# In a graph layer's scan, the last step of every fourth window takes its 128 table rows by single-row DMAs of SyncE instead of a GpSimd gather

**Trace summary.** One profiled execution on the slowest core, in us unless ns is written; L12 is line 12 of the kernel. 1 busy time (PEld: TensorE's weight loads), 2 busy tenths in 40 slices (PEclk: granted clock), 3 DMA queues, 4 the chain that ended last, 5 costly groups with the idle time before them and its releaser, 6 DMA issues.

```text
span 3218.6 us, 42466 instructions
## 1 busy us (share of the span) xinstructions
PE 1434.7 (45%) x7699; PEld 1189.4 (37%) x7699; DVE 2121.0 (66%) x5289; ACT 1517.2 (47%) x4761; POOL 1676.0 (52%) x1739
## 2 busy tenths in 40 slices
PE   5211111222222222222200000078599999999998
PEld 4111111111111111111100000067498888888898
DVE  6565555655555577777755555499677777767776
ACT  3344444444444477666644444433644443333343
POOL 6577777777777777777777777677100000000000
PEclk9555555555555555555555555599899999999999
DMA  7566666666666666666666666533200000000000
GB/s 212 166 231 225 227 222 230 220 231 224 223 224 223 220 225 223 223 223 224 217 212 216 214 212 213 188 62 57 82 6 7 8 8 8 8 8 7 14 8 10
DMA packets 177263, 479.76 MB, mean 149 GB/s; under 512 B 42481, under 2 KB 99899, under 8 KB 152073
## 3 DMA queue, kind: packets, MB, share of 16 engines
q1 hardware_dynamic: 112136, 358.07, 29.2%
q0 software_dynamic: 61536, 119.51, 15.9%
q10 hardware_dynamic: 3488, 0.86, 0.1%
HBM read 153.67 MB, written 324.64 MB: 149 GB/s over the span
## 4 chain that ended last, share of the span: by engine, by line
PE 31%; POOL 27%; issue 17%; DMA 13%; ACT 5%; DVE 5%; POOLq 0%; DVEq 0%; ACTq 0%; SPq 0%
POOL R L575 25%; PE bank L1086 17%; DMA R<-scratch_table,iw 12%; PE bank L1102 9%; PE bank L1037 3%; DVE AUX L1516 3%; ACT bank L678 2%; POOL R L556 1%; ACT bank L677 1%; DVE R L1384 1%; PE bank L1111 1%; DVE R L1381 0%; DMA scratch_table<-TB 0%; ACT L677 0%; ACT TB L777 0%
## 5 line engine op out<-in xcount | busy, mean ns | idle before, releaser
L575 POOL DMA_INDIRECT R<-scratch_table,iw x1568 | 1481.8, 945 | 477.8 <-issue 445.3
L1381 DVE SCALAR_TENSOR_TENSOR R<-R,AUX,bank 128x128 f32<-128x128 f32 x1568 | 538.5, 343 | 746.5 <-ACT bank L678 725.1
L677 ACT ACTIVATE bank<-R 128x128 f32<-128x128 f32 x1568 | 425.9, 272 | 849.7 <-DMA R<-scratch_table,iw 844.8
L1384 DVE SCALAR_TENSOR_TENSOR R<-R,AUX,bank 128x256 f32<-128x256 f32 x1568 | 743.9, 474 | 0.2 <-issue 0.2
L678 ACT ACTIVATE bank<-R 128x128 f32<-128x128 f32 x1568 | 552.3, 352 | 0.0
L938 PE MATMUL bank<-AUX 128*128 128x224 f32 (+2 forms) x588 | 234.2, 562 | 623.3 <-DVE CB L1399 385.4
L801 ACT ACTIVATE TB<-bank,bnb,bns 128x512 f32<-128x512 f32 (+1 forms) x416 | 289.3, 749 | 411.7 <-PE bank L1086 406.0
L938 PEld LDWEIGHTS bank<-AUX 128*128 128x128 f32 x588 | 160.8, 328 | 682.6 <-issue 435.3
L1647 DVE CAST TB_rounded<-TB 128x1024 fp32r<-128x1024 f32 (+1 forms) x208 | 138.0, 663 | 228.6 <-PE bank L1086 142.1
L1102 PE MATMUL bank<-R_rounded,TB_rounded 128*128 128x256 f32 x1568 | 268.8, 283 | 3.2 <-DVE X L1661 3.2
L1649 DVE TENSOR_TENSOR TB_rounded<-TB,TB_rounded 128x1024 fp32r<-128x1024 f32 (+1 forms) x208 | 242.1, 1164 | 7.1
(11 more groups left out here) (289 smaller groups left out, 2382.7 us busy)
## 6 DMA issues: line engine op xcount, KB each, us to landing
scratch_sums<-R SPq DMA_DIRECT2D x196, 1024.0 KB, 5.3
scratch_maxes<-R SPq DMA_DIRECT2D x196, 512.0 KB, 2.9
R<-scratch_table,iw POOLq DMA_INDIRECT x1568, 2.6
AUX<-scratch_xt SPq DMA_DIRECT2D x147, 128.0 KB
scratch_xt<-AUX SPq DMA_DIRECT2D x49, 128.0 KB
X<-in_x SPq DMA_DIRECT2D x3, 2048.0 KB, 18.1
out_y<-X SPq DMA_DIRECT2D x10, 512.0 KB
AUX<-in_L_ffn_W SPq DMA_DIRECT2D x4, 1024.0 KB, 9.2
```

The lines of the kernel that those rows point to most:

```text
L575: pool.indirect_dma_start(out=ring[:, u, 0:RW], out_offset=None, in_=tbl[:, :], in_offset=bass.IndirectOffsetOnAxis(ap=iw[:, u:u + 1], axi ...
L677: act.activation(pair[u % PR][:, 0:BF], ring[:, u, 0:BF], ACT.Copy)
L1381: v.scalar_tensor_tensor(out=stm[:, u, :], in0=stm[:, pv, :], scalar=neg[:, bass.ds(w * U + u, 1)], in1=pair[u % PR][:, 0:BF], op0=ALU.add ...
L1384: v.scalar_tensor_tensor(out=sts[:, u, :].rearrange("p (a b) -> p a b", a=2), in0=sts[:, pv, :].rearrange("p (a b) -> p a b", a=2), scalar ...
```

**Timings so far.**

| | us |
|---|---|
| median of 3 runs | 3221.36 (3220.51 to 3223.12) |
| the profiled execution, its own time | 3220.38 |
| its span in the profile | 3218.6 |
| GpSimd busy | 1676.0 (52%) |
| VectorE busy | 2121.0 (66%) |
| ScalarE busy | 1517.2 (47%) |
| TensorE matmuls busy | 1434.7 (45%) |
| chain that ended last, line 575 (gathers of the scan) | 25% of the span |
| chain that ended last, DMA of the gathered rows | 12% of the span |

**Computes.**

```python
x = x + gnn(xn, edge_index) + mix(xn[None])[0]
x = x + ffn(layernorm(x)[None])[0]

# gnn; N = 6250 nodes, E = 200000 edges, H = 8, B = 4, A = 3, F = 32; loops are added to src, dst
sym_w = dinv[src] * dinv[dst]
bases = node @ W_bases
comb = node @ W_comb + b_comb
msg = bases[src]
agg_sym = segment_sum(msg * sym_w[:, None], dst, num_segments=n)
agg_sum = segment_sum(msg, dst, num_segments=n)
agg_max = segment_max(msg, dst, num_segments=n)
h = einsum('nhk,nkf->nhf', weightings, aggregated).reshape(n, D) + conv_bias
```

**Modification.** The 98 windows are walked in bodies of four (6, 6, 6 and 5 of them), with the windows that are left over walked singly; GpSimd, ScalarE and SyncE get loops with bodies of four windows. In the last step of each body GpSimd issues no gather. In its place SyncE, in each of the body's eight half windows, reads 16 indices into registers and issues 16 DMAs of one row each (528 bytes) into a buffer `far`, which ScalarE reads in that step. The indices of these 23 steps are stored ahead to a DRAM scratch by four DMAs of single elements, before the table is stored, and 128 of them are loaded to one partition for each body. To free a semaphore, a step behind the scan waits on VectorE's own counter instead of one of its own, and the last of the 49 gathers behind the scan takes all 128 partitions.

```diff
--- before.py
+++ after.py
@@ -89,6 +89,16 @@
 
 
 RING2 = 2
+
+
+BODY = 4
+BODIES = tuple(n // BODY for n in (PAIRS, PAIRS, PAIRS, WIN - 3 * PASS))
+FAR_STEPS = sum(BODIES)
+PIECE = P // (2 * BODY)
+
+
+def far_before(ps):
+    return sum(BODIES[:ps])
 
 
 def done(n):
@@ -202,8 +212,11 @@
         o = U * (GS + ST)
         M, Mb, blockm, runw, runn = [R1[:, o + n * P:o + (n + 1) * P] for n in range(5)]
         m2, b_out, g_out = [R1[:, o + 5 * P + n * D:o + 5 * P + (n + 1) * D] for n in range(3)]
-        fix = R1[:, o + 5 * P + 3 * D:o + 5 * P + 3 * D + ST]
-        assert o + 5 * P + 3 * D + ST <= NT * D
+        o += 5 * P + 3 * D
+        fix = R1[:, o:o + ST]
+        far = R1[:, o + ST:o + ST + RW]
+        far_idx = R1[0:1, o + ST + RW:o + ST + RW + P].bitcast(I32)
+        assert o + ST + RW + P <= NT * D
         GR = 7
         got = AUX[:, 0:GR * ST].rearrange("p (u f) -> p u f", f=ST)
         prod = AUX[:, GR * ST:GR * ST + 2 * KC * D].rearrange("p (b k n) -> p b k n", b=2, k=KC)
@@ -283,6 +296,7 @@
 
         pairs_early, pairs_late = pair_slots((0, 6, 4, 5)), pair_slots((0, 6, 3, 7))
 
+        far_d = scratch["far"]
         tbl, xtd, Wd, e_d = scratch["tbl"], scratch["xtd"], (scratch["maxes"], scratch["sums"]), scratch["ends"]
         tbl_p = tbl.rearrange("(i p) f -> p i f", p=P)
         x_in = a["x"]
@@ -341,6 +355,8 @@
         indices_copied = sem("indices_copied")
         row_gathered = sems("row_gathered", U)
         row_weighted = sem("row_weighted")
+        far_rows_loaded = sem("far_rows_loaded")
+        far_indices_loaded = sem("far_indices_loaded")
         max_stepped = sem("max_stepped")
         sums_stepped = sem("sums_stepped")
         states_stored = sems("states_stored", 2)
@@ -387,7 +403,6 @@
 
         last_states_gathered = sems("last_states_gathered", GR)
         own_copied = sem("own_copied")
-        own_compared = sem("own_compared")
         weights_spread = sem("weights_spread")
         products_made = sem("products_made")
         h_summed = sem("h_summed")
@@ -470,13 +485,37 @@
             sp.dma_start(startsT[:, :], e_d[0:NT * P, :].rearrange("(i p) a -> i (p a)", p=P)).then_inc(starts_loaded, 16)
             sp.dma_start(Wd[0][P * T:P * T + 1, :], empty[:, 0:BF]).then_inc(ends_stored, 16)
             sp.dma_start(Wd[1][P * T:P * T + 1, :], empty[:, BF:ST]).then_inc(ends_stored, 16)
+            sp.wait_ge(runs_loaded, 16 * 7)
+            sp.wait_ge(padding_set, 5)
+            with nc.allow_non_contiguous_dma(reason="single indices of far steps"):
+                for ps in range(4):
+                    t0, s0, n = (ps * PASS + BODY) * U - 1, far_before(ps), BODIES[ps]
+                    sp.dma_start(far_d[s0 * P:(s0 + n) * P, :].rearrange("(s p) a -> p (s a)", p=P),
+                                 idx_all[:, t0:t0 + (n - 1) * BODY * U + 1:BODY * U]).then_inc(far_indices_loaded, 16)
             sp.wait_ge(table_made, 1)
             sp.dma_start(tbl_p, TB3).then_inc(table_stored, 16)
 
-            def window(w, loads=(None, None)):
+            def load_far_indices(s):
+                sp.dma_start(far_idx, far_d[bass.ds(s * P, P), :].rearrange("p a -> a p")).then_inc(far_indices_loaded, 16)
+
+            def load_far_rows(s, c):
+                if c == 0:
+                    sp.wait_ge(far_indices_loaded, s * 16 + 5 * 16)
+                    sp.sem_inc(waits_carried, 1)
+                _, nodes = nc.values_load_multi_w_load_instructions(far_idx[:, c * PIECE:(c + 1) * PIECE], engines=[mybir.EngineType.SP], min_val=0,
+                                                                    max_val=N - 1, skip_runtime_bounds_check_because="src holds node numbers, padding is 0")
+                for k, node_ in enumerate(nodes):
+                    p = c * PIECE + k
+                    sp.dma_start(far[p:p + 1, :], tbl[bass.ds(node_, 1), :]).then_inc(far_rows_loaded, 16)
+
+            def window(w, loads=(None, None), s=None, j=0):
 
 
                 for h in range(2):
+                    if s is not None:
+                        load_far_rows(s, 2 * j + h)
+                        if 2 * j + h == 2 * BODY - 1 and not (isinstance(s, int) and s == FAR_STEPS - 1):
+                            load_far_indices(s + 1)
                     if loads[h]:
                         load_tile(*loads[h])
                     sp.wait_ge(max_stepped, w * U + (h + 1) * HW + U)
@@ -496,17 +535,32 @@
             sp.wait_ge(bases_made, done(NT - 1))
             load_tile(0, 0, 0)
             load_tile(1, 1, 1)
+            sp.wait_ge(table_stored, 16)
+            sp.wait_ge(far_indices_loaded, 64)
+            load_far_indices(0)
             for ps in range(3):
                 n0 = ps * UNITS
                 for h in range(2):
                     load_tile(n0 + 2 + h, 2 + h, h)
-                with sp.Fori(0, PAIRS - 2) as i:
-                    window(i + ps * PASS, [(i * 2 + (n0 + 4 + h), i * 2 + (4 + h), h) for h in range(2)])
-                window(ps * PASS + PAIRS - 2, ((n0 + NT - 1, NT - 1, 0), None))
-
-                window(ps * PASS + PAIRS - 1, [(n0 + UNITS + h, h, h) if ps < 2 else None for h in range(2)])
+                with sp.Fori(0, BODIES[ps] - 1) as i:
+                    for j in range(BODY):
+                        window(i * BODY + (ps * PASS + j), [(i * (2 * BODY) + (n0 + 2 * j + 4 + h), i * (2 * BODY) + (2 * j + 4 + h), h) for h in range(2)],
+                               i + far_before(ps), j)
+                for j in range(BODY):
+                    k = PAIRS - BODY + j
+                    loads = [(n0 + 2 * k + 4 + h, 2 * k + 4 + h, h) for h in range(2)]
+                    if j == BODY - 2:
+                        loads[1] = None
+                    if j == BODY - 1:
+                        loads = [(n0 + UNITS + h, h, h) if ps < 2 else None for h in range(2)]
+                    window(ps * PASS + k, loads, far_before(ps) + BODIES[ps] - 1, j)
                 window(ps * PASS + PAIRS)
-            with sp.Fori(3 * PASS, WIN) as w:
+            with sp.Fori(0, BODIES[3] - 1) as i:
+                for j in range(BODY):
+                    window(i * BODY + (3 * PASS + j), s=i + far_before(3), j=j)
+            for j in range(BODY):
+                window(3 * PASS + (BODIES[3] - 1) * BODY + j, s=FAR_STEPS - 1, j=j)
+            with sp.Fori(3 * PASS + BODIES[3] * BODY, WIN) as w:
                 window(w)
 
             sp.wait_ge(h_summed, done(NT - 1))
@@ -565,8 +619,8 @@
             pool.wait_ge(table_stored, 16)
             pool.dma_start(b_out, row_of(a["L0_mix_b_out"])).then_inc(rows_loaded, 16)
             pool.dma_start(g_out, row_of(a["L0_mix_g_out"])).then_inc(rows_loaded, 16)
-            with pool.Fori(0, WIN) as w:
-                for u in range(U):
+            def window(w, far_step):
+                for u in range(U - 1 if far_step else U):
                     if u % HW == 0:
                         pool.wait_ge(indices_copied, w * 2 + u // HW + 1)
                     if u % 4 == 0:
@@ -574,6 +628,13 @@
                         pool.sem_inc(waits_carried, 1)
                     pool.indirect_dma_start(out=ring[:, u, 0:RW], out_offset=None, in_=tbl[:, :],
                                             in_offset=bass.IndirectOffsetOnAxis(ap=iw[:, u:u + 1], axis=0)).then_inc(row_gathered[u], 16)
+
+            for ps in range(4):
+                with pool.Fori(0, BODIES[ps]) as i:
+                    for j in range(BODY):
+                        window(i * BODY + (ps * PASS + j), j == BODY - 1)
+                with pool.Fori(ps * PASS + BODIES[ps] * BODY, (ps + 1) * PASS if ps < 3 else WIN) as w:
+                    window(w, False)
 
             pool.wait_ge(indices_copied, 2 * WIN + 2)
             pool.wait_ge(states_stored[0], 32 * WIN + 32)
@@ -592,8 +653,7 @@
             pool.wait_ge(ends_stored, 64)
 
             for i in range(NT):
-                R = P if i < NT - 1 else LAST
-                g, at = got[0:R, i % GR, :], bass.IndirectOffsetOnAxis(ap=pos[0:R, i:i + 1], axis=0)
+                g, at = got[:, i % GR, :], bass.IndirectOffsetOnAxis(ap=pos[:, i:i + 1], axis=0)
                 pool.wait_ge(own_copied, i + 1)
                 pool.indirect_dma_start(out=g[:, 0:BF], out_offset=None, in_=Wd[0][:, :], in_offset=at).then_inc(last_states_gathered[i % GR], 16)
                 pool.indirect_dma_start(out=g[:, BF:ST], out_offset=None, in_=Wd[1][:, :], in_offset=at,
@@ -667,15 +727,22 @@
             act.wait_ge(bn_var_made, 1)
             act.activation(bnt[:, :, :].rearrange("p a b -> p (a b)"), bns[:, :, :].rearrange("p a b -> p (a b)"), ACT.Sqrt).then_inc(bn_root_made, 1)
 
-            def window(w, hook, pair):
+            def window(w, hook, pair, last_gathers, far_step=None):
                 for u in range(U):
                     if u % 2 == 0:
                         act.wait_ge(max_stepped, w * U + (U + u + 2 - PR))
```

(44 more changed lines are left out.)

**Outcome.** New time over old: 1.155, so slower.

The kernel took 3720.53 us (3714.56 to 3725.29) against 3221.93 us before (median of four): a ratio of 1.155, 95% interval 1.1535 to 1.1565. That is 499 us slower, and outside the predicted range.

The account below looks back on a forecast made before the run. The prediction took GpSimd's gathers to bound the scan: 3221.4 us, less 28.7 us for 23 gathers, plus 4 us for the index stores, gave 3197 us, between 3188 and 3300.

Parts of the forecast that it names:

- GpSimd bounds the scan: Scan of 98 windows: gathers start 1.25 us apart, 0.945 us busy plus 0.30 us of issue.
- 23 gathers fewer save 28.7 us: GpSimd in the scan: 23 of 1568 gathers go, saving 28.7 us while GpSimd stays the bound.
- a row DMA at 0.44 us: SyncE, each half window: 0.25 us for a small DMA plus 0.19 us for the address; sixteen take 7.0 us.
- The step that failed: SyncE, each 9.83 us half window: 8.7 us of work leaves 1.1 us for reading 16 registers and a longer loop.
- strongest way to the other side: SyncE paces the scan at 10.3 us for each of 184 half windows, ending near 3289 us; slower overall had chance 0.40.
- GpSimd's lead of 12 rows: Last 16 rows, issued when used: ScalarE may wait 2 to 3 us once in four windows, which this lead covers.
- 4 us for the index stores of single elements: Ahead of the table store: 2944 small packets lie before it in the queue, an estimated 4 us added.

**Why the prediction was wrong.**

The main cause of the loss is that SyncE ran out of time. With sixteen row DMAs and a register read in each half window it took 12.4 us from one pair of state stores to the next (the median; 12.7 us in the mean), where GpSimd's gathers need 9.83 us, so SyncE paces the scan. From first to last gather the scan went from 1958.4 to 2432.4 us, 474.0 of the 494.2 us between the two profiled spans. SyncE's idle time for VectorE's states and TensorE's tiles fell from 1631 to 152 us. Parts of the load were nearly free: the 184 register reads with one row DMA behind each gave 3237.2 us, all 2944 row DMAs with the 16 registers read only once gave 3233.6 us; the complete change took 3720.5 us. That is the mark of a budget that overflows, and speaks against row DMAs or reads that disturb the others' transfers.

The second of these kernels is not the row DMAs alone, as it doesn't work out an address for each row either, some 1.4 us less for sixteen. With the addresses the rows alone would hardly fit: in the kernel whose reads were moved ahead of the stores, a half window without other waits took 11.0 us without a tile load and 11.7 us with one (medians). Less the 1.2 us of its read that leaves an estimated 9.7 to 10.4 us, mostly over GpSimd's 9.83.

Point by point:

- The forecast said that GpSimd bounds the scan, one gather each 1.25 us, and that 23 gathers fewer save 28.7 us while this holds. The bound was read rightly. It did not hold once SyncE had more to do, so nothing of the 28.7 us was seen. Even with the registers read once and the address work gone the scan took 1953.2 us, 4 us less than the 1957.3 us of the same loops with all rows gathered. SyncE still had 17% of the chain that ended last there, and ScalarE waited 104.0 us for the rows of the DMAs; which of the two held the scan was not separated.
- It put a row DMA at 0.44 us, from the smallest DMAs and the gap between two stores, 7.0 us for sixteen. Behind a read sixteen took 6.5 to 6.9 us. This term was right, for rows that don't stand directly behind the stores: there sixteen took 8.3 us.
- **The step that failed** is the one without a row: it left 1.1 us in each half window for reading 16 registers and for a longer loop, and took it as likely that this was enough. The read alone took 3.58 us at the median. With 1.7 us of old work and 6.7 us of rows that makes 12.0 us. Undisturbed the read took 1.13 us, and by the same sum a half window would have taken an estimated 9.5 us, under 9.83: what overran the room is mainly the hold-up of some 2.4 us behind the state stores, which the forecast had nowhere. It had named SyncE's overflow as its strongest way to the other side, but with 0.1 us for each row, 10.3 us for each half window and 3289 us in all; the median measured was 12.4 us. The kind was right, and the 1.1 us of room a third of what the read took.
- The same 1.1 us was to cover the loop, and that part was short too. The packets of SyncE's instruction queue rose from 45 to 167 (57 with the loops alone). After each of the 15 jumps back to the start of a body SyncE stood still for 3.4 to 5.9 us, 71 us in all, as between 233.5 and 237.4 us; with one row DMA for each read the same jumps took 0.3 us or less. Part of it was regained: the read behind such a stop was a short one (1.13 to 1.44 us). The Trainium skill, Runtime: NRT & Kernel Launch, section "Instruction fetch mechanics", says that most engines hold 512 instructions, in two blocks of 256, and that a taken branch to a target outside them waits for a fetch. The trace agrees with such a wait: a body of 495 recorded instructions stopped at its jumps, one of 135 did not.
- It counted on GpSimd's lead of 12 rows to cover the last 16 of a step's 128 rows, which are issued in the half window that uses them. ScalarE waited 423.6 us for them in 23 steps, not 2 to 3 us each. With the registers read once it was 104.0 us, 4.5 us each. So this was mostly a result of SyncE's delay, but the estimate was low as well.
- Ahead of the scan it added 4 us for the index stores of single elements. They cost 14.9 us: up to 3 KB each, they took 13.6 us to land (the median), and the 3.2 MB of the table waited in the queue behind them. With them taken out, the four-window loops with all rows gathered ran at 3219.6 us, as the kernel before.

Why a read is long was settled in part. Directly behind the two state stores (1.5 MB) it took 3.6 us. Ahead of them, behind row DMAs, it took 1.23 us. At the start of a body, 4.3 us behind the stores, it took 1.15 us; where the jump to the start of the body took only 0.3 us, in the kernel with one row DMA for each read, the read there took 3.0 to 3.6 us like the others. So it is neither the sixteen registers nor the row DMAs, but the stores just issued. It is not the read alone either: moved ahead, it left its place to the row DMAs, whose groups went from 6.5 to 8.3 us (medians), and of the 390 us that the shorter reads would be worth only 112 came. Whether the engine is held by the stores' descriptors or by traffic to memory stays open. The same page of the Trainium skill gives about 200 ns a register for a register load, which it describes as a read from HBM; by that figure sixteen would take 3.2 us, an estimate. Here the indices lie in on-chip memory and the measurement differs: 1.13 us undisturbed, 0.07 us a register, so the 3.6 us behind the stores are no price by the register.

Open is also how the 474 us are split between the reads and the address work of the rows, since the kernel with the registers read once dropped both, and what the change would give with fewer rows for each half window, which wasn't tried.

**What to carry to other kernels.**

Before work is moved to an idle-looking queue engine, add up its time for one round of the loop that it serves, and leave a margin for every instruction that the trace has no row for: 8.3 us idle of 9.98 looked ample and was overrun. Here a load that fitted cost next to nothing and one that overflowed cost hundreds of microseconds, so an unpriced term next to a tight budget should weigh more than the gain behind it (28.7 us hoped for, 499 us lost). Measure such a term alone first: here a kernel with the reads and one row each would have shown 3.7 us at once.

**What the runs showed of the hardware that was not expected.**

- A read of 16 registers from on-chip memory took 1.13 us at rest and mostly 3.3 to 4.1 us directly behind two stores of 0.5 and 1 MB; row DMAs put in that place were stretched instead, single ones to 1.07 us from 0.228 us.
- Stores of 2944 single 4-byte elements, 11.8 KB in all, held up the queue for about 14 us, as long as the 3.2 MB of the table need (14.6 us).
- A jump back over a loop body of 495 recorded instructions stopped SyncE for 3.4 to 5.9 us, one over 135 instructions for 0.3 us or less.
- Of the register reads whose values nothing used, none was in the trace: an experiment has to use what it reads.
